# A two-block fp32 residual network on one core: tile-wise units 1 and 2, another order in the moments stage, and a last quad finished by units

### What does this kernel compute?

```python
out = relu(bn(conv(x, w1, b1, 1, 0)))      # 512 -> 128, 1x1
out = relu(bn(conv(out, w2, b2, 1, 1)))    # 128 -> 128, 3x3
out = bn(conv(out, w3, b3, 1, 0))          # 128 -> 512, 1x1
x = relu(x + softplus(residual_scale)[0] * out)
# block 2: no batch norm, scalar biases
out = conv(x, w1, 'VALID') + bias1b
out = conv(out + bias2a, w2, 'SAME') + bias2b
out = conv(out + bias3a, w3, 'VALID') + bias3b
x = relu(out * rscale + rbias + x)
```

### What was edited?

It has three parts. **The start**: units 1 and 2 are loaded as eight tile loads in place of two unit loads, unit 0's tiles are multiplied in the order 1, 0, 3, 2, and unit 1 is treated as unit 2 is, one plain tile and three split ones. **The moments stage**: ACT normalises quad 2 ahead of the first batch's split, and quads 4 and 6 one and two batches later; DVE rectifies quad 3 ahead of the first batch's split, quad 5 one batch earlier. **The end**: the last quad's products run in the order 2, 3, 0, 1, with `conv_d` of the quad before them in between; the last quad is then finished unit by unit, unit 15 first, and stored by units. The diff, shortened, with eight columns of indent taken off:

```diff
-TILED = (2, 3, 4, U - 1)
+TILED = (1, 2, 3, 4, U - 1)
 def landed(u):
-    return x_loaded[u % XQ], 16 * (u // XQ if u % XQ == 0 else u // XQ + 1)
+    return x_loaded[u % XQ], 16 * (u // XQ if u % XQ < 3 else u // XQ + 1)
+def tile_landed(u, c):
+    if u < 3:
+        return (x0_loaded, x1_loaded, x2_loaded)[u][c], 16
+    return landed(u)
...
 def slot_d(q, c):
-    return {Q - 4: (SZ, SX, SZ, SX), Q - 3: (SZ, SY, SZ, SX), Q - 2: (SZ, SX, SY, SW), Q - 1: (SZ, SX, SY, SW)}.get(q, (SZ,) * CT)[c]
+    return {Q - 4: (SZ, SX, SZ, SX), Q - 3: (SZ, SY, SZ, SX), Q - 2: (SZ, SX, SZ, SX), Q - 1: (SW, SZ, SX, SY)}.get(q, (SZ,) * CT)[c]
...
-    for u in range(1, XQ):
-        load_x(u)
-    for c in range(CT):
-        sync.wait_ge(x0_loaded[c], 16)
-    load_x(XQ)
-    for u in range(XQ + 1, U):
-        sync.wait_ge(x_loaded[u % XQ], 16 * ((u - 1) // XQ if u % XQ == 0 else u // XQ))
+    for u in range(1, 3):
+        for c in range(CT):
+            sync.dma_start(x[:, u, c, :], x_in[:, u, c, :]).then_inc(tile_landed(u, c)[0], 16)
+    load_x(3)
+    for u in range(XQ, U):
+        if u < XQ + 3:
+            for c in range(CT):
+                sync.wait_ge(*tile_landed(u - XQ, c))
+        else:
+            sync.wait_ge(*landed(u - XQ))
...
-    for q in range(Q - 2):
+    for q in range(Q - 3):
-    for c in range(2 * CT - 1):
-        q = Q - 2 + c // CT
-        sync.wait_ge(y_ready, 2 * (Q - 2) + c + 1)
-        sync.dma_start(out[:, 2 * q:2 * q + 2, c % CT, :], x_quad(q, c % CT)).then_inc(out_stored, 16)
-    for k in range(2):
-        sync.wait_ge(y_ready, 2 * (Q - 2) + 2 * CT + k)
-        sync.dma_start(out[:, U - 2 + k, CT - 1, :], x[:, U - 2 + k, CT - 1, :]).then_inc(out_stored, 16)
-    sync.wait_ge(out_stored, 16 * (Q - 2 + 2 * CT + 1))
+    for u in (U - 6, U - 5):
+        sync.wait_ge(y_ready, u + 1)
+        sync.dma_start(out[:, u, :, :], x[:, u, :, :]).then_inc(out_stored, 16)
+    for c in range(CT):
+        sync.wait_ge(y_ready, U - 4 + c + 1)
+        sync.dma_start(out[:, U - 4:U - 2, c, :], x_quad(Q - 2, c)).then_inc(out_stored, 16)
+    finished = U - 4 + CT
+    for u, tiles in ((U - 1, (0, 2)), (U - 1, (2, 4)), (U - 2, (0, 2)), (U - 2, (2, 3)), (U - 2, (3, 4))):
+        finished += tiles[1] - tiles[0]
+        sync.wait_ge(y_ready, finished)
+        sync.dma_start(out[:, u, tiles[0]:tiles[1], :], x[:, u, tiles[0]:tiles[1], :]).then_inc(out_stored, 16)
+    sync.wait_ge(out_stored, 16 * (Q - 3 + 2 + CT + 5))
...
     def split_high(u):
-        act.wait_ge(*landed(u))
+        if u >= 3:
+            act.wait_ge(*landed(u))
+                if u < 3:
+                    act.wait_ge(*tile_landed(u, c))
...
+    split_high(1)
...
+    normalise2(ACT_RELU[1])
-        if i == 0:
-            normalise2(ACT_RELU[1])
-        if i == 2:
+        if i == 3:
-        if i == 4:
+        if i == 6:
...
-    def finish_half(k):
-        act.wait_ge(sum_ready, CT * Q + k)
-        half = x[:, U - 2 + k, CT - 1, :]
-        nc.scalar.activation(half, half, ACT.Relu, bias=bias_y[:, 0:1]).then_inc(y_ready, 1)
+    def evacuate_last():
+        act.wait_ge(m_done, 4 * (Q - 1) + 1)
+        act.wait_ge(t2l_ready, Q - 1)
+        for k in range(2):
+            last = nc.scalar.activation(t2f[:, k * N:k * N + N], ps[:, SW, 0:N], ACT.Copy, scale=0.5)
+        last.then_inc(ta_ready, 1)
+    def high_unit(i, k):
+        act.wait_ge(unit_ready, i + 1)
+        if i == 0:
+            act.wait_ge(d_done, CT * (Q - 2))
+        part = slice(k * N, k * N + N)
+        nc.scalar.activation(halves_t2(Q - 1)[0][:, part], t2f[:, part], ACT.Identity, bias=bias_t2[:, 0:1]).then_inc(unith_ready, 1)
+    def finish_unit(i, k):
+        for c in range(CT):
+            act.wait_ge(sum_ready, CT * (Q - 1 + i) + c + 1)
+            tile = x[:, U - 2 + k, c, :]
+            nc.scalar.activation(tile, tile, ACT.Relu, bias=bias_y[:, 0:1]).then_inc(y_ready, 1)
...
-    evacuate_m(Q - 1)
+    evacuate_last()
-    high_t2(Q - 1)
-    for c in range(CT):
+    finish_tile(Q - 2, 0)
+    high_unit(0, 1)
+    for c in range(1, CT):
-    for c in range(CT - 1):
-        finish_tile(Q - 1, c)
-    for k in range(2):
-        finish_half(k)
+    high_unit(1, 0)
+    finish_unit(0, 1)
+    finish_unit(1, 0)
...
+    split_low(1)
...
+    rectify2(1)
-        if i in (1, 4):
-            rectify2(1 + i // 4)
+        if i == 3:
+            rectify2(2)
...
     def t2_last(q):
-        dve.wait_ge(m_done, 4 * q + 4)
-        dve.wait_ge(tb_ready, q + 1)
+        dve.wait_ge(m_done, 4 * q + (2 if q == Q - 1 else 4))
+        dve.wait_ge(*((ta_ready, Q) if q == Q - 1 else (tb_ready, q + 1)))
...
-    def sum2_half(k):
-        dve.wait_ge(d_done, CT * Q + k)
-        half = x[:, U - 2 + k, CT - 1, :]
-        nc.vector.scalar_tensor_tensor(half, ps[:, slot_d(Q - 1, CT - 1) + k, 0:N], scal[:, RSCALE:RSCALE + 1], half,
+    def t2_unit(i, k):
+        dve.wait_ge(m_done, 4 * (Q - 1) + 3 + i)
+        dve.wait_ge(t2_ready, Q)
+        part = slice(k * N, k * N + N)
+        nc.vector.scalar_tensor_tensor(t2f[:, part], ps[:, slot_m(Q - 1, 1 - k), 0:N], -1.0 if k else 1.0, t2f[:, part],
+                                       ALU.mult, ALU.add).then_inc(unit_ready, 1)
+    def low_unit(i, k):
+        dve.wait_ge(unith_ready, i + 1)
+        high, low = halves_t2(Q - 1)
+        part = slice(k * N, k * N + N)
+        nc.vector.scalar_tensor_tensor(low[:, part], t2f[:, part], bias_t2[:, 0:1], high[:, part].bitcast(F32),
+                                       ALU.add, ALU.subtract).then_inc(unitl_ready, 1)
+    def sum2_unit(i, k, c):
+        dve.wait_ge(d_done, CT * (Q - 1 + i) + c + 1)
+        tile = x[:, U - 2 + k, c, :]
+        nc.vector.scalar_tensor_tensor(tile, ps[:, slot_d(Q - 1, c) + k, 0:N], scal[:, RSCALE:RSCALE + 1], tile,
...
-    t2_sum(Q - 1)
-    low_t2(Q - 1)
+    t2_unit(0, 1)
+    sum2(Q - 2, 1)
+    low_unit(0, 1)
+    sum2(Q - 2, 2)
+    sum2(Q - 2, 3)
+    t2_unit(1, 0)
+    sum2_unit(0, 1, 0)
+    low_unit(1, 0)
-        sum2(Q - 2, c)
-    for c in range(CT - 1):
-        sum2(Q - 1, c)
-    for k in range(2):
-        sum2_half(k)
+        sum2_unit(0, 1, c)
+    for c in range(CT):
+        sum2_unit(1, 0, c)
...
+        for i, c in enumerate((1, 0, 3, 2) if u == 0 else (0,)):
+            pe.wait_ge(*tile_landed(u, c))
+            last = nc.tensor.matmul(ps[:, bank, 0:N], raw[:, c, :], x[:, u, c, :], start=i == 0, stop=u == 0 and i == CT - 1)
-            pe.wait_ge(*landed(u))
-        for c in range(CT if u < 2 else 1):
-            if u == 0:
-                pe.wait_ge(x0_loaded[c], 16)
-            last = nc.tensor.matmul(ps[:, bank, 0:N], raw[:, c, :], x[:, u, c, :], start=c == 0, stop=u < 2 and c == CT - 1)
-        if u >= 2:
...
-    unit1(1)
-    for u in range(2, U):
+    for u in range(1, U):
...
-        elif q == Q - 2:
-            if c < 2:
-                pe.wait_ge(sum_ready, CT * q - 1 + c)
-            elif c == 2:
-                pe.wait_ge(ta_ready, Q)
-            else:
-                pe.wait_ge(t2_ready, Q)
-            pe.wait_ge(sum_ready, CT * (q - 1) + c + 1)
+            pe.wait_ge(sum_ready, CT * q - 1 + c)
-        if q == Q - 1 and c == CT - 1:
-            for k in range(2):
-                part = slice(k * N, k * N + N)
-                three(slot_d(q, c) + k, wd, c, high[:, part], low[:, part], True, True).then_inc(d_done, 1)
-        else:
-            tile(slot_d(q, c), wd, c, high, low, True, True, (t2l_ready, q + 1)).then_inc(d_done, 1)
+        tile(slot_d(q, c), wd, c, high, low, True, True, (t2l_ready, q + 1)).then_inc(d_done, 1)
+    def conv_d_unit(i, k, c):
+        if c == 0:
+            pe.wait_ge(unith_ready, i + 1)
+            pe.wait_ge(unitl_ready, i + 1)
+        if i == 0:
+            pe.wait_ge(*((t2_ready, Q), (sum_ready, CT * (Q - 2) + 3), (sum_ready, CT * (Q - 2) + 4), (unit_ready, 2))[c])
+        part = slice(k * N, k * N + N)
+        high, low = halves_t2(Q - 1)
+        three(slot_d(Q - 1, c) + k, wd, c, high[:, part], low[:, part], True, True).then_inc(d_done, 1)
...
-    for k in range(4):
-        conv_m(Q - 1, k)
-    for c in range(CT):
+    conv_m(Q - 1, 2)
+    conv_m(Q - 1, 3)
+    conv_d(Q - 2, 0)
+    conv_m(Q - 1, 0)
+    for c in range(1, CT):
-    for c in range(CT):
-        conv_d(Q - 1, c)
+    conv_m(Q - 1, 1)
+    for i, k in enumerate((1, 0)):
+        for c in range(CT):
+            conv_d_unit(i, k, c)
```

More of the change, by code:

```diff
@@ L162, in build @@
             sem(n) for n in ("par_loaded", "w0_loaded", "w0u_loaded", "w03_loaded", "w1_loaded", "w3t_loaded"))
-        x0_loaded = [sem(f"x0_loaded{c}") for c in range(CT)]
+        x0_loaded, x1_loaded, x2_loaded = ([sem(f"x{u}_loaded{c}") for c in range(CT)] for u in range(3))
         x_loaded = [sem(f"x_loaded{i}") for i in range(XQ)]
@@ L197, in build @@
             sem(n) for n in ("t2_ready", "t2h_ready", "t2l_ready", "d_done", "sum_ready", "y_ready"))
```

(1 more changed line is left out.)

### Where does the old version spend its time?

The page is one execution under the profiler, slowest core; times in us unless marked ns, Lnnn a source line. Parts: engine busy times, 40 slices in busy tenths (PEclk is TensorE's granted clock), DMA queues, the critical chain, the costliest instruction groups (busy, mean ns, idle before and its releaser), DMA issues.

```text
span 280.5 us, 3933 instructions
## 1 busy us (share of the span) xinstructions
PE 269.4 (96%) x1482; PEld 249.7 (89%) x1482; DVE 236.0 (84%) x379; ACT 196.2 (70%) x266; POOL 32.6 (12%) x33
## 2 busy tenths in 40 slices
PE   7999999999999998999999999999999999999990
PEld 3588886999999967978898999999999999999990
DVE  1488897999999768699899799897997997979591
ACT  3477863789768659579795854976958849283683
POOL 0000003000000049826000202002002000000000
PEclk9999999999999999999999999999999999999997
DMA  7999904100000010000000000050050130522287
GB/s 249 417 426 424 419 24 138 63 0 2 0 0 0 2 39 0 2 0 1 2 0 0 2 0 0 4 229 0 2 229 0 68 163 0 231 116 115 86 331 272
DMA packets 6818, 28.44 MB, mean 101 GB/s; under 512 B 912, under 2 KB 3472, under 8 KB 5904
## 3 DMA queue, kind: packets, MB, share of 16 engines
q1 hardware_dynamic: 6512, 27.79, 24.9%
q10 hardware_dynamic: 288, 0.40, 0.4%
HBM read 15.35 MB, written 12.85 MB: 101 GB/s over the span
## 4 chain that ended last, share of the span: by engine, by line
PE 88%; DVE 4%; ACT 3%; DMA 1%; issue 0%; ACTq 0%; SPq 0%; DVEq 0%
PE ps L1161 34%; PE ps L1147 20%; PE ps L1150 10%; PE ps L1128 8%; PE ps L1119 6%; PE ps L1232 4%; ACT x L619 2%; PE ps L1215 2%; PE ps L1209 2%; DMA x<-x_dram 1%; PE ps L1101 1%; DVE x L1002 1%; DVE x L960 1%; ACT at L536 0%; PE ps L1261 0%
## 5 line engine op out<-in xcount | busy, mean ns | idle before, releaser
L574 ACT ACTIVATE x<-x,shift 128x784 f32<-128x784 f32 x32 | 30.1, 948 | 12.7 <-DVE x L960 12.4
L960 DVE SCALAR_TENSOR_TENSOR x<-ps,scale,x 128x784 f32<-128x784 f32 x32 | 32.7, 1031 | 1.0 <-PE ps L1150 0.8
L965 DVE TENSOR_TENSOR xl<-x,xh 128x784 fp32r<-128x784 f32 x28 | 26.9, 996 | 7.8 <-ACT xh L581 7.8
L1161 PE MATMUL ps<-vh,wu0h 128*128 128x364 f32 (+1 forms) x96 | 32.2, 335 | 0.3 <-ACT vh L480 0.3
L1161 PE MATMUL ps<-vh,wu0l 128*128 128x364 f32 (+1 forms) x96 | 32.0, 333 | 0.0
L1161 PE MATMUL ps<-vh,wu1l 128*128 128x364 f32 (+1 forms) x96 | 32.0, 333 | 0.0
L1161 PE MATMUL ps<-vh,wu1h 128*128 128x364 f32 (+1 forms) x96 | 31.9, 333 | 0.0
L1002 DVE SCALAR_TENSOR_TENSOR x<-ps,scal,x 128x784 f32<-128x784 f32 x31 | 31.5, 1029 | 0.0
L1161 PE MATMUL ps<-vl,wu0h 128*128 128x364 f32 (+1 forms) x96 | 30.8, 334 | 0.0
L581 ACT ACTIVATE xh<-x 128x1568 fp32r<-128x1568 f32 x14 | 21.1, 1510 | 2.5 <-PE ps L1150 2.4
L1161 PE MATMUL ps<-vl,wu1h 128*128 128x364 f32 (+1 forms) x96 | 21.6, 333 | 0.0
(11 more groups left out here) (216 smaller groups left out, 703.2 us busy)
## 6 DMA issues: line engine op xcount, KB each, us to landing
x<-x_dram SPq DMA_DIRECT2D x15, 784.0 KB, 7.8
out_dram<-x SPq DMA_DIRECT2D x6, 1568.0 KB, 5.2
out_dram<-x SPq DMA_DIRECT2D x7, 392.0 KB, 3.7
raw<-w_dram SPq DMA_DIRECT2D x1, 1088.0 KB, 5.5
raw<-w_dram SPq DMA_DIRECT2D x1, 576.0 KB, 8.6
raw<-w_dram SPq DMA_DIRECT2D x2, 256.0 KB, 3.1
x<-x_dram ACTq DMA_DIRECT2D x2, 196.0 KB, 3.9
x<-x_dram SPq DMA_DIRECT2D x2, 196.0 KB, 4.2
```

The source lines that it names most:

```text
L574: nc.scalar.activation(x_quad(q, c), x_quad(q, c), ACT.Relu, bias=shift3[:, c:c + 1]).then_inc(x1_ready, 1)
L960: nc.vector.scalar_tensor_tensor(x_quad(q, c), ps[:, bank:bank + 2, 0:N], scale3[:, c:c + 1], x_quad(q, c), ALU.mult, ALU.add).then_inc(s_ ...
L965: nc.vector.tensor_tensor(pair(xl[:, c, :]), x_quad(q, c), pair(xh[:, c, :]).bitcast(F32), ALU.subtract).then_inc(xl_ready, 1)
L1161: return nc.tensor.matmul(by_row(ps[:, bank, 0:N])[:, :, a:RW - b], wu[part][:, TILE[k] + dw, :], by_row(v[:, k, :])[:, :, b:RW - a], star ...
```

### What were the times without the change?

| | |
|---|---|
| median of 3 runs | 281.67 us (281.30 to 282.41) |
| the profiled execution | 282.2 us |
| its span, first to last record | 280.5 us |
| PE busy | 269.4 us (96%), 1482 instructions |
| DVE busy | 236.0 us (84%) |
| ACT busy | 196.2 us (70%) |
| POOL busy | 32.6 us (12%) |
| transfers | 28.44 MB, 101 GB/s over the span |

### What happened to the run time?

Change in run time: -0.97%.

The changed kernel takes **278.95 us** (median of 4 runs, 278.92 to 279.15) against 281.61 us (281.3 to 282.41) for the kernel before, run beside it: ratio 0.9903, 95% interval 0.9882 to 0.9924. That is 2.66 us less where the sum of the prediction has 3.95; 277.7 was forecast, and 278.95 lies in the range. The profiled execution took 279.15 us, its span is 277.3 us (before: 282.2 and 280.5).

The account below looks back on a forecast made before the run. PE was taken to bound most of the span, except at the start, the moments stage and the end. Their gains, 1.4 + 0.65 + 1.9 = 3.95 us off the median 281.67, gave 277.7 us, range 276.6 to 279.6.

Parts of the forecast that it names:

- The start, 1.4 us: Start: PE begins 1.0 us earlier, unit 1 split saves 0.35, faster clock comes earlier; limited by data, 1.4 us booked.
- the floor at unit 5: Start: unit 5 lands at 16.1, is split by ACT and DVE, so PE's split matmuls end at 20.3, against 22.4.
- the 0.4 us set aside: Start: allowance for slower tile loads of units 1 and 2; 0.3 us more for each, less if rates lie closer.
- behind unit 5 PE is slower per unit (2.27) than the loads (1.9) and keeps what it gained: Start, after unit 5: a split unit costs PE 2.27 us, a load 1.9, so the start's gain lasts.
- The moments, 0.65 us: Moments stage: turn 4 follows without PE's 0.74 us wait for quad 3; gain 0.65 us, bounds 0.3 and 1.0.
- The end, 1.8 to 1.9 us: End: compute gives 0.2 us, earlier stores empty the queue for the last ones; gain 1.8 to 1.9, bounds 0.2 and 2.4.
- the start's lower bound of 0.9: Start: smallest gain expected, 0.9 us; all lower bounds of the three parts together give 1.4 us.
- The signs: Whole kernel: times named to show the forecast, such as unit 6 at 20.8 to 21.3 and last landing 3.9 us earlier.
- small loads do stream: Start, rival denied here: each of eight tile loads costs 0.4 us more on the queue, total 280.5; chance 6%.
- no pause dropped the clock: Start and moments, rival denied here: PE's new pauses drop it to 1.2 GHz, 2.35 us each time; slower, 4%.
- The stores stay the bound: End, rival: one transfer engine lags and the end keeps 0.2 of its 1.9 us, total 279.4; chance 18%.
- the clock rises as late as before: Start, rival: the faster clock comes no earlier; start 0.9, moments 0.5, end 1.9, total 278.4; chance 12%.

Follow-up runs that it names:

- e1: The kernel before with the start's part of the change alone: 281.51 us, ratio to before 1.0010.
- e9: The kernel before with the moments' and the end's parts, without the start's: 279.14 us, beside 279.10 for the changed kernel.
- e4: The changed kernel with the load of w0u issued behind unit 12 instead of unit 9, its copies and splits two steps later: 278.51 us, ratio to before 0.9901.
- e3: The kernel before with the end's part of the change alone: 279.94 us, ratio to before 0.9950.
- e2: The kernel before with the order of the moments stage alone: 281.06 us, ratio to before 0.9974.
- e8: The changed kernel with units 1 and 2 each loaded in one transfer, still split by tiles: 279.05 us, ratio to before 0.9927.
- e10: The changed kernel once more, unaltered, as the measure for its neighbours on the same chip: 279.10 us.
- e11: The changed kernel with w0u's load behind unit 11, its ACT copies one step later, its three sums moved from DVE to POOL: 278.05 us, ratio to before 0.9883.

### Why was the prediction right, and where it was wrong?

The direction, the range and two of three terms held; the miss of 1.2 us in the forecast is one term. That the time still lies in the range is partly luck: the start's 0 is under its own lower bound of 0.9, and the other two terms, which came as forecast, kept the sum inside.

- **The start, 1.4 us: wrong, it is worth 0** (e1: 0.1 us slower than before, e9: 0.04 slower than the change). Up to unit 6 the steps were right: PE at 4.5 (4.43), the level earlier (6.0), the floor at unit 5 that ends with DVE; the loads by tiles cost none of the 0.4 us set aside, so unit 6 came at 20.34, not 20.8. The step that failed is "behind unit 5 PE is slower per unit (2.27) than the loads (1.9) and keeps what it gained". It counts only the loads of units. From unit 5 to unit 10 PE builds up 5 x 0.37 = 1.85 us of distance to the data. Between units 9 and 10 travel the 576 KB of w0u, 1.4 us, and in the same microseconds one transfer engine fetches 16 KB of instructions, after which its packets land 1.24 us behind the other fifteen (28.09 against 26.85 for unit 10). 2.64 is more than 1.85; in before it is 1.4, since PE's slower start leaves the fetch behind unit 10. Of 1.9 us at unit 6, 1.08 were left at the end of the stage, and DVE, with as much work as PE from there on, would have let little more through (e4: 0.3 of 0.93); batch norm's small steps took another 0.39.
- **The same step had a second fault**: the gain was measured against one execution. In the profile of before the level came at 10.2 us, and the text took that for the kernel's state. Another execution with the same start (e3) has it 4 us earlier and waits at unit 10 instead. The sum should have asked how much of the 4.7 us at the low level the median run has; the spread of 1.1 us of three runs was the hint.
- **The moments, 0.65 us: right** (0.71 in the profile, 0.7 by e2's ratio, with an interval of 0.2 to 1.2). In all profiles the time from the second convolution's start to the last moments is 67.3 us in the old order and 66.6 in the new.
- **The end, 1.8 to 1.9 us: right in size, its split a little off.** The compute gives nothing: from the second convolution's start to ACT's end are 226.24 us before and 226.35 in e3, 0.1 more where 0.2 less was forecast, since PE's new order costs 0.45 instead of 0.2 (product 1 ends at 268.03, 0.2 behind the forecast moved by the 1.4 won before it). The stores give 1.9 (4.31 to 2.44 us from ACT's end to the landing), 1.7 was forecast. Net 1.75 in the profiles; the timed runs of e3 have 1.4, with an interval of 0.8 to 2.0.
- **Sum with the start at 0**: 281.67 - 0.65 - 1.85 = 279.2; measured 278.95.
- **A slip in the working**: the start's lower bound of 0.9 comes to 1.1 by its own terms (9.7 + 5 x 2.27 + 0.2 = 21.3, against 22.4). It moves nothing else.
- **The signs**: unit 6 came at 20.34, ahead of the 20.8 to 21.3 named. Behind it they fell short: the last moments came 1.40 us earlier (1.9 to 2.2 named), PE's end 0.9 (1.9), ACT's 1.25 (2.3), the last landing 3.1 (3.9), its store in 2.4.
- **The rivals.** The stores did not stay the bound, small loads do stream, no pause dropped the clock (0.997 against 0.993). "The stores stay the bound" gave 279.4 and "the clock rises as late as before" 278.4, both nearer than the forecast in their number, and both for a reason that didn't hold: the stores gave what was forecast, and even with the early level nothing of the start was kept.
- The Trainium skill, "DMA: Bandwidth & Descriptors", section "Rules for kernel authors", wants 1 MiB in a transfer. The trace disagrees for queued loads: unit 5 lands at 15.94 behind eight loads of 0.2 MB for units 1 and 2 and at 16.08 (16.20 in e8) behind whole ones, and e8 with whole loads is not faster. (The fit of 2.0 us plus the bytes, which the prediction quotes beside it, is given on that page for transfers issued by GpSimd; these are issued by SP and ACT.)

### What carries over to other kernels?

Before a gain at one stage's start is booked, follow the load queue to the stage's end with everything on it, weights and instruction fetches too, and add up the second engine's work: here PE had 1.85 us of distance where 2.64 us of other transfers stood, 1.24 of them a fetch that its own earlier start had brought forward, and DVE lay right behind. A single profile shows one draw of the clock; where the runs spread, the difference of two profiles is not the difference of the medians, and the part alone, timed, says more than both. At the end of this kernel the queue of stores was worth more than the last engine's work: stores that leave as early as their data are ready took 2.4 us instead of 4.2.

### What did the runs show of the hardware?

- An instruction fetch of 16 KB takes 0.9 to 1.5 us on one of the sixteen transfer engines; each profile holds twelve of them. In the change the one at 24.19 us (1.11 us long) makes unit 10's load late by 1.24 us and with it those queued behind, since a load is there only when all sixteen engines are done (fifteen of them at 26.85, the last at 28.09). The fetches follow PE: the first begins with 194 to 207 of PE's records in all fourteen profiles, and so at 24.05 to 26.93 us as PE is early or late. The Trainium skill, "Runtime: NRT & Kernel Launch", section "Instruction fetch mechanics", calls such a crossing "mostly hidden"; here it is not when transfers are full and an engine waits for each load.
- The moment at which TensorE goes to 2.4 GHz varies between executions: for the same start at 10.2, 9.9, 9.6 and at or before 5.9 us. The Trainium skill, "TensorE: Matmul & The Clock Gate", section "Part 1: The HAM clock gate", says that it varies from run to run and puts the ramp's cost under 1% of a typical span; here the runs of before spread over 2.3 us, 0.8%, of which no run shows how much is the clock's.
- One sum of 128x384 f32 takes 0.54 us on DVE (e10) and 1.0 to 2.1 us on POOL (e11; spans on POOL are rough).
